# Attention nodes with keys made one unit ahead, across nodes, and lengths from one-column matmuls

**Trace summary.** How to read it: one execution, slowest core, us unless ns; L and a number is a source line. 1 busy time by engine, 2 the same in 40 slices (tenths; PEclk the granted TensorE clock), 3 DMA queues, 4 the chain that set the end, 5 groups by cost and what they waited for, 6 DMA issues and landing times.

```text
span 4167.3 us, 64814 instructions; the slowest of 8 cores (4159.7 to 4167.3 us)
## 1 busy us (share of the span) xinstructions
PE 3944.5 (95%) x18981; PEld 1706.4 (41%) x18981; DVE 2339.9 (56%) x4160; ACT 2607.4 (63%) x2953; POOL 124.6 (3%) x177
## 2 busy tenths in 40 slices
PE   7888899999999999999999999999999999999996
PEld 3222234444344444444443444443444443444433
DVE  4567641667524666326666236665246665257766
ACT  3678843888616889206888008886128884149995
POOL 1000000000000000000000000000000000000001
PEclk9999999999999999999999999999999999999998
DMA  6300115213152011443031343031250022310325
GB/s 148 41 1 1 24 46 81 33 16 50 39 91 40 16 31 33 100 83 47 16 55 26 101 61 53 16 53 24 61 81 15 16 48 66 83 25 6 65 48 101
DMA packets 188738, 202.45 MB, mean 49 GB/s; under 512 B 131718, under 2 KB 131894, under 8 KB 187704
## 3 DMA queue, kind: packets, MB, share of 16 engines
q0 software_dynamic: 47824, 99.63, 16.4%
q1 hardware_dynamic: 140352, 98.59, 9.5%
q10 hardware_dynamic: 232, 0.10, 0.0%
HBM read 234.98 MB, written 62.91 MB: 71 GB/s over the span
## 4 chain that ended last, share of the span: by engine, by line
PE 74%; issue 10%; ACT 9%; DVE 5%; DMA 1%; ACTq 0%; DVEq 0%; POOL 0%; POOLq 0%
PE pt L592 15%; PE pt L566 11%; PE pt L790 11%; PE pt L808 10%; PE pt L494 7%; PE pt L502 7%; ACT att L1033 4%; PE pt L880 3%; PE pt L599 3%; ACT lnt L992 2%; PE pt L660 1%; PE pt L683 1%; ACT slots L1033 1%; ACT kh L1006 1%; PE pt L849 1%
## 5 line engine op out<-in xcount | busy, mean ns | idle before, releaser
L1033 ACT ACTIVATE att<-pt,negM 128x1024 bf16<-128x1024 f32 x1536 | 1643.4, 1113 | 334.8 <-PE pt L790 225.1
L790 PE MATMUL pt<-qh,kh 128*128 128x512 bf16 x3072 | 912.4, 379 | 45.9 <-ACT att L1033 40.8
L808 PE MATMUL pt<-att,slots 128*128 128x512 bf16 x3072 | 913.2, 379 | 4.9 <-ACT att L1033 2.8
L1392 DVE TENSOR_TENSOR tre<-att 128x1024 bf16<-128x1024 bf16 x768 | 528.3, 688 | 278.6 <-ACT att L1033 277.7
L790 PEld LDWEIGHTS pt<-qh,kh 128*128 128x128 bf16 x3072 | 286.2, 97 | 444.0 <-issue 157.0
L494 PE MATMUL pt<-slots,wx 128*128 128x512 bf16 x1792 | 459.8, 380 | 1.6 <-DVE stat L1305 1.1
L808 PEld LDWEIGHTS pt<-att,slots 128*128 128x128 bf16 x3072 | 296.4, 98 | 356.1 <-issue 16.9
L1395 DVE TENSOR_TENSOR tre<-tre 128x1024 bf16<-128x1024 bf16 x576 | 398.9, 693 | 60.7 <-DVE tre L1392 0.9
L502 PE MATMUL pt<-slots,ksl 128*128 128x512 bf16 x1536 | 387.3, 379 | 0.0
L969 ACT ACTIVATE slots<-pt,beT 128x1024 bf16<-128x1024 f32 x56 | 62.4, 1115 | 509.9 <-PE pt L592 509.9
L1033 ACT ACTIVATE slots<-pt,negM 128x1024 bf16<-128x1024 f32 (+1 forms) x320 | 297.3, 985 | 91.7 <-PE pt L660 75.3
(11 more groups left out here) (168 smaller groups left out, 3442.4 us busy)
## 6 DMA issues: line engine op xcount, KB each, us to landing
slots<-n_sp SPq DMA_DIRECT2D x40, 512.0 KB, 16.0
wv<-fWe POOLq DMA_DIRECT2D x24, 512.0 KB, 20.6
wx<-fWq POOLq DMA_DIRECT2D x24, 512.0 KB, 12.0
wu<-fWv POOLq DMA_DIRECT2D x24, 512.0 KB, 14.9
wu<-fWo POOLq DMA_DIRECT2D x24, 512.0 KB, 12.3
n_sp<-slots SPq DMA_DIRECT2D x24, 512.0 KB, 2.6
wek_sp<-fWe POOLq DMA_DIRECT2D x5, 2048.0 KB, 31.6
wv<-fWk POOLq DMA_DIRECT2D x20, 512.0 KB, 11.1
```

The source lines that it names most:

```text
L790: m = t.matmul(out[:, r * 512:(r + 1) * 512], kh[:, hb * T + kc * 128:hb * T + (kc + 1) * 128], qbuf(u), start=True, stop=True)
L808: m = t.matmul(pO[ui % 2], sl(Aof[tag], kc * 1024 + h * 128, 128), a[:, r * 512:(r + 1) * 512], start=(kc == 0), stop=(kc == 15))
L1033: exd.tell(s.activation(a, src, AF.Exp, bias=negM[:, nm:nm + 1], scale=0.125 if tag == "l" else 1.0), (u, p))
L1392: trd.tell(v.tensor_tensor(part if k else whole, tile(i - 1), tile(i), ALU.add), seq[i])
```

**Starting point.**

| | before |
|---|---|
| profiled execution, time | 4168.8 us |
| its span | 4167.3 us |
| spans of the eight cores | 4159.7 to 4167.3 us |
| all times measured | 4168.79 and 4514.01 us, median 4341.4 us |
| granted TensorE clock, mean | 0.992 to 0.993 |
| TensorE busy (matmuls) | 3944.5 us, 95% |
| ScalarE busy | 2607.4 us, 63% |
| VectorE busy | 2339.9 us, 56% |
| chain that ended last | TensorE 74%, issue 10%, ScalarE 9%, VectorE 5% |

**Task.**

```python
xn = layernorm(x)
s = attn(xn)                              # 16 heads of 64, causal, layernorm after
nodes = {-1: xn}; lind = 0
for c in range(6):
    nsrc = min(c + 1, 5); snode = c - nsrc
    eq, ek, ev = lind + nsrc - 1, lind, lind + nsrc // 2
    q = ew[c, 0] * (nodes[c - 1] @ We[eq] + be[eq])
    k = ew[c, 1] * (nodes[snode] @ We[ek] + be[ek])
    v = ew[c, 2] * (nodes[snode + nsrc // 2] @ We[ev] + be[ev])
    o = softmax((q @ Wq[c]) (k @ Wk[c])^T / sqrt(128)) (v @ Wv[c]) @ Wo[c]   # 8 heads of 128
    nodes[c] = act_w[c] * o + q
    lind += nsrc
out = x + s * silu(layernorm(nodes[5]))
```

**Patch.** Key blocks are made one unit further ahead: beside unit i of a node stands block i + 5, and beside the last five units of nodes 0 to 3 the first five blocks of the next node. Nodes 0 and 5 still make their first blocks in the dense stretch, five of them instead of four. Queries always stand first in a unit. A length is now made with the squares as the weights, 128 at a time, and one column of ones as the moving operand, so that lengths lie on the partitions in four columns. VectorE takes their maximum per partition, multiplies the identity by it, and a matmul of the ones with this diagonal spreads it over all partitions, where a second maximum follows. The key norm moves into the next unit's step 0, the spreads into step 5.

```diff
+    k_beside, k_unit = {}, {}
+    for c in range(6):
+        for i, u in enumerate(secs[c][0]):
+            j = i + 5
+            if j < 32:
+                block = (c, j // 4, j % 4)
+            elif 1 <= c + 1 < 5:
+                block = (c + 1, (j - 32) // 4, (j - 32) % 4)
+            else:
+                continue
+            k_beside[u] = block
+            k_unit[block] = u
+
+    def first_k(c):
+
+        return [(0, 0), (0, 1), (0, 2), (0, 3), (1, 0)] if c in (0, 5) else []
+
     def makes_k(u):
-        return u[1] < 7
+        return u in k_beside
...
-        first = "k" if u[2] == 3 and makes_k(u) else "q"
-        second = "q" if first == "k" else "k"
-        for kind, p in ((first, 0), (second, 3)):
-            if (kind == "q" and after_unit(u)) or (kind == "k" and makes_k(u)):
-                out[kind] = [(p, 0, 3), (p + 1, 3, 6), (p + 2, 6, 8)]
+        kinds = (["q"] if after_unit(u) else []) + (["k"] if makes_k(u) else [])
+        for kind, p in zip(kinds, (0, 3)):
+            out[kind] = [(p, 0, 3), (p + 1, 3, 6), (p + 2, 6, 8)]
...
-        out += [("V", i) for i in range(12)] + [("K", 0), ("K", 1), ("q", 0), ("V", 12), ("V", 13),
-                                                ("Kn", 0), ("Kn", 1), ("qn", 0), ("V", 14), ("V", 15)]
+        ks = [i for i in range(3) if first_k(c)]
+        out += [("V", i) for i in range(12)] + [("K", i) for i in ks] + [("q", 0), ("V", 12), ("V", 13)]
+        out += [("Kn", i) for i in ks] + [("qn", 0), ("V", 14), ("V", 15)]
...
-            def norm(kind, u, second):
+            def norm(kind, u):
...
-                if kind == "q":
-                    t.wait_ge(qsq.sem, qsq[u])
-                    qnm.tell(t.matmul(pL, ones_sq[:, :], sqb[:, 0:QW], start=True, stop=True), u)
-                else:
-                    t.wait_ge(ksq.sem, ksq[u])
-                    knm.tell(t.matmul(pL, ones_sq[:, :], sqb[:, QW:2 * QW], start=True, stop=True), u)
+                if kind == "k" and u in qnx.at:
+                    t.wait_ge(qnx.sem, qnx[u])
+                done, ready, c0 = (qnm, qsq, 0) if kind == "q" else (knm, ksq, 8)
+                t.wait_ge(ready.sem, ready[u])
+                for j in range(4):
+                    a = c0 // 8 * QW + j * 128
+                    m = t.matmul(pL[:, c0 + j:c0 + j + 1], sqb[:, a:a + 128], ones_sq[:, 0:1],
+                                 start=True, stop=True)
+                done.tell(m, u)
+
+            def spread(u):
+
+                prev = before_unit(u)
+                if u in qdg.at:
+                    t.wait_ge(qdg.sem, qdg[u])
+                elif u in knx.at:
+                    t.wait_ge(knx.sem, knx[u])
+                if prev in kdg.at:
+                    t.wait_ge(kdg.sem, kdg[prev])
+                    kbm.tell(t.matmul(pL[:, 256:384], ones_sq[:, :], kdiag[:, :], start=True, stop=True), prev)
+                if u in qdg.at:
+                    qbm.tell(t.matmul(pL[:, 128:256], ones_sq[:, :], qdiag[:, :], start=True, stop=True), u)
...
-                    if kind != "F" and p == ((4, 6) if u[2] == 3 and makes_k(u) else (4, 7))[n_th]:
-                        norm(kind, u, n_th == 1)
+                    if kind != "F" and n_th == 0 and p == 4:
+                        norm(kind, u)
...
+                if 8 <= i < n and i % 8 == 0 and late_k(units[i // 8 - 1]):
+                    norm("k", units[i // 8 - 1])
+                if 0 <= i < n and i % 8 == 5:
+                    spread(units[i // 8])
...
+        def q_lengths(u):
+
+            v.wait_ge(qnm.sem, qnm[u])
+            chained(v.reduce_max(stat[:, 0:1], pL[:, 0:4], axis=AX.X))
+            qdg.tell(v.tensor_scalar(qdiag[:, :], identb[:, :], stat[:, 0:1], None, ALU.mult), u)
+
+        def k_lengths(u):
+
+            b = k_beside[u][2]
+            v.wait_ge(knm.sem, knm[u])
+            knx.tell(v.reduce_max(stat[:, 8 + b:9 + b], pL[:, 8:12], axis=AX.X), u)
+            if ends_k(u):
+                v.wait_ge(knx.sem, knx[u])
+                chained(v.reduce_max(stat[:, 12:13], stat[:, 8:12], axis=AX.X))
+                kdg.tell(v.tensor_scalar(kdiag[:, :], identb[:, :], stat[:, 12:13], None, ALU.mult), u)
...
+        def q_longest(u):
+
+            v.wait_ge(qbm.sem, qbm[u])
+            qnx.tell(v.reduce_max(stat[:, 1:2], pL[:, 128:256], axis=AX.X), u)
+            v.wait_ge(qnx.sem, qnx[u])
+            guard(after_unit(u), stat[:, 1:2])
...
             for u in units:
...
                 if prev is not None:
                     sum_tiles(prev, 3)
+                    if late_k(prev):
+                        k_lengths(prev)
                     total(prev)
                 sum_tiles(u, 0)
                 evict(u, kinds[0])
                 sum_tiles(u, 1)
-                length(u, kinds[0])
+                if kinds[0] == "q":
+                    q_lengths(u)
+                if kinds[0] == "k":
+                    k_lengths(u)
                 if prev is not None:
                     finish(prev)
+                if prev is not None and ends_k(prev):
+                    k_longest(prev)
+                if kinds[0] == "q":
+                    q_longest(u)
                 evict(u, kinds[1])
                 sum_tiles(u, 2)
-                length(u, kinds[1])
```

More of the change, by code:

```diff
@@ L95, in build_nc @@
     t128 = e(nc.sbuf_tensor("t128", [128, 128], BF16))
+    qdiag, kdiag = t128, blk
     beT = e(nc.sbuf_tensor("beT", [128, 160], F32))
@@ L176, in makes_bias, with late_k, ends_k @@
         return u[0] != "l" and u[0] < 5 and u[1] * 4 + u[2] == FIRST_FUSED + 16
-    def makes_k(u):
-        return u[1] < 7
+    k_beside, k_unit = {}, {}
[12 more added lines that the diff above has]
+        return [(0, 0), (0, 1), (0, 2), (0, 3), (1, 0)] if c in (0, 5) else []
+    def makes_k(u):
+        return u in k_beside
+    def late_k(u):
+        return makes_k(u) and after_unit(u) is not None
+    def ends_k(u):
+        return makes_k(u) and k_beside[u][2] == 3
     def groups(u):
@@ L304, in build_nc @@
     qnx, knx = tally("q_norm_max"), tally("k_norm_max")
+    qdg, kdg = tally("q_diagonal"), tally("k_diagonal")
+    qbm, kbm = tally("q_spread_mm"), tally("k_spread_mm")
+    kfx = tally("k_head_max")
     ngd = tally("guard")
@@ L325, in build_nc @@
             qsq.mark(("up", tag, i))
-        for i in range(2):
+        for i in range({"l": 2, 0: 3, 5: 3}.get(tag, 0)):
             ksq.mark(("up", tag, i))
@@ L344, in build_nc @@
             if after_unit(u):
-                for t in (qmm, qev, qsq, qnm, qnx):
+                for t in (qmm, qev, qsq, qnm, qdg, qbm, qnx):
                     t.mark(u)
@@ L350, in build_nc @@
                     t.mark(u)
+                if ends_k(u):
+                    for t in (kdg, kbm, kfx):
+                        t.mark(u)
             if fused(u) is not None:
@@ L462, in first_squares @@
             return att[:, k * 1024:(k + 1) * 1024]
-        return (prs, bnc)[k][:, 0:1024]
+        return (prs, bnc, att[:, 3072:4096])[k][:, 0:1024]
     def k_source(tag):
@@ L617, in dense_section @@
                             t.wait_ge(ksd.sem, ksd[7])
-                    for g in range(2):
-                        m = k_group(nxt, 0, 2 * k + g, p[:, g * 512:(g + 1) * 512])
+                    if k == 2:
+                        t.wait_ge(k_slices(nxt)[1].sem, k_slices(nxt)[1][(nxt, 1)])
+                        m = k_group(nxt, 1, 0, p[:, 0:512])
+                    else:
+                        for g in range(2):
+                            m = k_group(nxt, 0, 2 * k + g, p[:, g * 512:(g + 1) * 512])
                 elif kind == "q":
@@ L625, in dense_section @@
                     t.wait_ge(ksq.sem, ksq[("up", nxt, k)])
-                    for g in range(2):
+                    for g in range(1 if k == 2 else 2):
                         m = t.matmul(p[:, g * 512:(g + 1) * 512], norm_lhs(nxt),
@@ L767, in attention @@
                 if makes_bias(u):
-                    users.insert(users.index(("k", u)) + 1 if u[2] < 3 else users.index(("q", u)) + 1, ("b", u))
+                    users.insert(users.index(("k", u)) + 1, ("b", u))
             def scores(i):
@@ L780, in scores @@
                         wait_tile(t, (sec, "q", 0))
-                        for j in range(2):
-                            wait_tile(t, (sec, "K", j))
                     else:
                         t.wait_ge(qev.sem, qev[prev])
-                        if qt == 0:
-                            t.wait_ge(kev.sem, kev[prev])
+                    if qt == 0 and (tag, h, 3) in k_unit:
+                        t.wait_ge(kev.sem, kev[k_unit[(tag, h, 3)]])
+                    elif qt == 0:
+                        for j in range(3):
+                            wait_tile(t, (sec, "K", j))
                 hb, out = h % 2, pt[i % 2]
@@ L821, in row_sum @@
                     t.wait_ge(knx.sem, knx[u])
+                if before_unit(u) in kfx.at:
```

(80 more changed lines are left out.)

**Effect.** Run time went down by 1.2%.

| | before | after |
|---|---|---|
| profiled execution, time | 4168.8 us | 4121.4 us |
| time of the undisturbed executions | 4168.4 to 4168.8 us | 4119.2 to 4121.4 us |
| span of the profiled execution | 4167.3 us | 4119.8 us |
| ratio after / before | | 0.9879, 95% interval 0.9841 to 0.9917 |
| TensorE busy | 3944.5 us | 3874.6 us |

The change saves about 48 us, 1.2%.

What follows compares the result with a forecast made beforehand. The prediction took TensorE to bound the attention of the six nodes. Norms 27, keys 3 and filled idle time 14, less 8 for ScalarE, gave 36 us below 4168.8 us: 4132 us, range 4106 to 4160 us.

Steps and rivals of the forecast that it cites:

- VectorE's shorter reductions lie off the path: In the norms: VectorE's reductions get shorter, but this was given no saving in the sum.
- The norms: Attention's query and key norms: 76.5 us of wide matmuls become 36.8 us plus 12.5 us of spreads, saving 27 us.
- ScalarE's share: Node 5 and units without a fused portion elsewhere: ScalarE's exponentials set the pace once TensorE is lighter, taking 8 us off.
- the forecast's prices: TensorE norms: 216 ns per matmul of 512 columns, 25 ns per one-column matmul, a quarter of 216 ns per spread.
- Work taken off the dense stretches: Dense stretches: four nodes lose 36 matmuls, 31.1 us; nodes 0 and 5 gain nine each, 3.9 us.
- The idle time of the last head: Attention takes 14 more blocks, 24.2 us; about half the last head's idle TensorE time is filled, 14 us over four nodes.
- The way to the other side: Spread inside a unit: tile sums delay the diagonal 0.4 us in 186 units, adding 74 us, ending near 4207 us.

**Why the prediction fell short: right in its direction and its range, with a term put at nothing.**

The forecast was 4132 us, 37 below before, in a range of 4106 to 4160. Measured were 4120.6 us, 48 below.

**The main cause.** The largest part of the 48 us is the keys of the next node's first head, made beside the attention of the last head instead of in the dense stretch: without it the kernel took 4156.5 us, 35.9 more. The second is the cheap norm: with matmuls of 512 columns put back the kernel took 4146.0 us, 25.4 more. Against both stands the third part, keys a unit further ahead inside a node with a fifth block in the dense stretch: alone it made the kernel 10.6 us slower. 35.9 + 25.4 − 10.6 = 50.7, 2 to 3 us above the measured 48. The third number is read from the cores of one die and the others from the slowest core, and parts that are undone one at a time need not add up.

**The step that failed.** The forecast said that VectorE's shorter reductions lie off the path. It gave the waits for VectorE and the order of the work inside a unit no term. Both were worth something.

- At a change of head in an unfused unit the first exponential waited 1.3 us, in three places 1.6 to 1.7, for VectorE's bound, since the query length was the last work of the unit; 17 such waits were 23.1 us. In a fused unit TensorE waited 0.35 us for VectorE's squares of the queries, whose norm stood late in the unit. With keys a unit ahead and queries first a change of head fell from 13.08 to 12.74 us in fused units and from 12.23 to 11.60 in unfused ones, with the wide norms. Five nodes with about 3.1 us each and node 5 with 3.8 make 19 us. Queries first alone did not do it (12.50 us, and 4173.0 us in all).
- The same order took back 11 us. In the other unfused units, 60 of them, the key norm left the end of the unit, where TensorE idles for another engine anyway, for the next unit's step 0. With the wide norms they rose from 11.35 to 11.53 us.

**The norms (27 us, of which ScalarE was to take 8 back): the cost right, ScalarE's share too large.** The matmul of one column cost 25 to 28 ns and a spread 0.05 us, and fused units fell by 0.17 us with the cheap norms, from 12.73 to 12.56, where 2 × 0.216 − 8 × 0.025 − 0.054 = 0.18 was to be had. Unfused units gained 0.12, from 11.53 to 11.41. By the forecast's prices 368 wide norms turned cheap, less 232 spreads, are 30.2 us; 25.4 were measured, so ScalarE kept 4.8 us and not 8. The Trainium skill, "TensorE: Matmul & The Clock Gate", section "Back-to-back issue gap", has an issue floor of about 25 ns for few columns and a gap of about 56 ns for an isolated matmul of 128 columns; the trace agrees with both. The same section puts a sustained stream of loads and matmuls of 512 columns at about 131 ns each; here such a stream keeps 216 ns, and the measurement decides.

**Work taken off the dense stretches (31.1 us off four, 3.9 us onto those of nodes 0 and 5): right in the net, 27.2 forecast against 26.3 measured.** The parts were both larger: 33.4 off and 7.1 on. The step that missed them counted matmuls alone; in a dense stretch with five blocks TensorE also waits 2.0 us for VectorE before the first scores.

**The idle time of the last head (14 blocks of 24.2 us, 14 us of them filled, so 10.2 us on the attention): right.** A unit with a key block took 11.42 us and one without 10.79, so a block of 8 matmuls, 1.72 us of TensorE, cost 0.63 us there. Over a whole node five blocks of 8.6 us made the attention of nodes 0 to 3 3.2 to 4.6 us longer than in the kernel without the crossing, 0.78 us a block on average. Fourteen of them are 11 us.

**The sum.** As an estimate, 27 − 5 for the norms, 26 − 11 for the keys and 19 − 11 for the order make 45 of the 48 us, where the forecast had 27 − 8, 27 − 10 and nothing. The largest miss is the last one, 8 us net.

**What stays open.** With all parts of the change unfused units took 11.41 us, 0.06 more than before. With the key norm moved back to step 7 they took 11.39, so with cheap norms its place explains 0.02. Neither engine is full there: ScalarE waits for the scores of steps 2 and 3 (0.33 and 0.25 us), TensorE for the exponential of step 6 (0.39 us). What holds them at 11.4 us is not shown.

**The way to the other side, the spread waiting 0.4 us in each unit: did not happen.** TensorE waited 0.3 us for both kinds of spread over the whole span. VectorE had the diagonal ready about 0.9 us before its matmul started.

**What to carry to other kernels.**

Read the length of one repeated unit, for each kind of unit, before and after: four numbers here (fused, unfused, change of head, last head) told the parts of a change that the totals mixed. Work that fills TensorE's idle time can cost well under its length: here 0.63 us for 1.72 us of matmuls, near the 0.57 us that ScalarE takes for the block's eviction (that the eviction sets the cost is my reading, no run took it away). The same work in a dense stretch cost its full length and the wait behind it. When a small piece of work moves, ask whether its old place was idle time: a matmul of 0.22 us moved from the end of a unit into its busy part went with 0.18 us a unit. When a bound is made of two lengths, it is late by whichever comes last; putting one of them first helps only if the other is already done.

**What the runs showed that was not expected.**

- The changed kernel's unfused units are longer than before, 11.41 against 11.35 us, with less TensorE work in them. The cheap norms are not the reason, since they shortened these units from 11.53 us. The new order lengthened them. That two score buffers couple the engines step by step is my reading of what is left; no run took the coupling apart.
- A fifth key block in a dense stretch cost 3.3 to 5.0 us, about twice its 1.72 us of matmuls and a norm of 0.22; a wait of 2.0 us of the first scores for VectorE stands behind it.
- Dense stretches of the same work differ by 1.65 us, within one kernel and between kernels (207.2 and 208.9, 212.2 and 213.9 us). The granted clock shows why. In the kernel before, the stretches ahead of nodes 2, 3 and 4 (208.8 to 208.9 us) begin at the lower of its two levels, 1.2 GHz, and the one ahead of node 5 (207.2 us) at the full 2.4 GHz, as windows at these four places have it (the number before the last two is the clock):

```profile
1689.00:1692.00 3.00, 3.00 (x8) 1.16 (x8) 0.69 (x1) 1.23 (x2) 0.00 (x0) 0.50 0.00 0
2290.00:2292.90 2.90, 2.90 (x8) 1.03 (x7) 0.69 (x1) 0.95 (x2) 0.00 (x0) 0.50 0.00 0
2891.00:2893.50 2.50, 2.50 (x7) 0.91 (x6) 0.69 (x1) 1.19 (x2) 0.00 (x0) 0.50 0.02 7
3490.00:3494.00 4.00, 3.90 (x18) 1.79 (x19) 0.69 (x1) 1.23 (x2) 0.00 (x0) 1.00 0.02 4
```

In all four places TensorE had just waited 1.6 us for the last row sum of the node, among other waits of the last head. The changed kernel has the drop ahead of nodes 1, 2 and 4 and not ahead of nodes 3 and 5, so a comparison of single stretches can be off by 1.65 us.
